# Two stacked graph layers: where the output transposes, residual adds and layer-norm steps of batches 0 to 6 are placed

## What was changed

In output units 2 to 7 (`done` is the unit's batch less 2) TensorE turns the finished result of batch `done` into PSUM bank 5 at tile 3, and waits for the add before `turn` of tile 4 writes the bank. VectorE adds at tile 4 (behind `mask` of tile 6), sums at tile 5, centres at tile 6, and takes the variance in the next unit's tile 1. POOL squares at the end of its share of the unit. Batches 6 and 7 stay behind the last unit, with squares on ScalarE, and the scaling of all batches.

```diff
--- before.py
+++ after.py
@@ -182,7 +182,9 @@
         cat = sb("cat", [P, HEADS, N])
 
 
-        squares = [w.rearrange("p a n -> p (a n)").rearrange("p (b t f) -> p b t f", b=B // 2, f=F) for w in (masked[:], probs[:, 0:2])]
+        def square(b):
+
+            return w_heads[:, 0:T // 2, :].rearrange("p a (i f) -> p (a i) f", f=F).unsqueeze(1)
         ps = ctx.enter_context(nc.psum_tensor("ps", [P, 8, HALF], FP32))
 
         def pair_in(q):
@@ -512,7 +514,7 @@
                 act.wait_ge(s("h_t"), b + 1)
                 act.activation(x2[:, b], ps[:, 7, :].bitcast(FP16), ACT.Copy).then_inc(s("h_x2"), 1)
 
-            def unit(v, first=False, last=False, out_unit=False, h_batch=None, prev_out=None, next_out=None, back=None):
+            def unit(v, first=False, last=False, out_unit=False, h_batch=None, prev_out=None, next_out=None, back=None, done=None):
                 prev_out = out_unit if prev_out is None else prev_out
                 for t in range(T):
                     if t == 4 and back is not None:
@@ -571,18 +573,19 @@
             unit(v0, out_unit=True, prev_out=False, back=1)
             unit(v0 + 1, out_unit=True, h_batch=B - 1, back=2)
             for b in range(2, B - 1):
-                unit(v0 + b, out_unit=True, back=b + 1)
-            unit(v0 + B - 1, last=True, out_unit=True)
+                unit(v0 + b, out_unit=True, back=b + 1, done=b - 2)
+            unit(v0 + B - 1, last=True, out_unit=True, done=B - 3)
             take_sum(v0 + B - 1, 0)
             take_sum(v0 + B - 1, 1)
             take_proj(v0 + B - 1, True)
             act.wait_ge(s("probs"), 8 * (v0 + B) + 2)
             act.wait_ge(s("pT"), 4 * (v0 + B))
-            for half in range(2):
-                act.wait_ge(s("ln1_centred"), half + 1)
-                act.activation(squares[half], x1[:, 4 * half:4 * half + 4], ACT.Square).then_inc(s("ln1_square"), 1)
-                act.wait_ge(s("ln1_var"), half + 1)
-                var = ln_var[:, 4 * T * half:4 * T * half + 4 * T]
+            for b in (B - 2, B - 1):
+                act.wait_ge(s("ln1_centred"), b + 1)
+                act.wait_ge(s("ln1_var"), b)
+                act.activation(square(b), x1[:, b:b + 1], ACT.Square).then_inc(s("ln1_square"), 1)
+                act.wait_ge(s("ln1_var"), b + 1)
+                var = ln_var[:, 0:T * b + T] if b == B - 2 else ln_var[:, T * b:T * b + T]
                 act.activation(var, var, ACT.Sqrt).then_inc(s("ln1_sqrt"), 1)
 
 
@@ -900,7 +903,14 @@
                 if part == 3:
                     last.then_inc(s("h_made"), 2)
 
-            def unit(v, first=False, last=False, out_unit=False, h_batch=None, prev_out=None, next_out=None, back=None):
+            def output(b, bank):
+
+                pe.wait_ge(s("cat"), 2 * (B * HEADS + b) + 4)
+                for t in range(T):
+                    last_t = nc.tensor.transpose(ps[:, bank, t * F:t * F + F], cat[0:F, b, t * P:t * P + P], ident[0:F, 0:F])
+                last_t.then_inc(s("zo"), 1)
+
+            def unit(v, first=False, last=False, out_unit=False, h_batch=None, prev_out=None, next_out=None, back=None, done=None):
                 o = out_unit
                 prev_out = o if prev_out is None else prev_out
                 next_out = o if next_out is None else next_out
@@ -923,6 +933,8 @@
                     if t >= BY_DMA:
                         if t == BY_DMA and h_batch is not None:
                             pe.wait_ge(s("h_lo"), 2 * h_batch + 2)
+                        if t == BY_DMA and done is not None:
+                            pe.wait_ge(s("x1_done"), done + 1)
                         turn(v, t)
                     if t == 0 and not last:
                         pe.wait_ge(s("y_out"), 2 * v + 2)
@@ -932,6 +944,9 @@
                     if t == 2 and not last:
                         pe.wait_ge(s("y_out"), 2 * v + 3)
                         make_y(v + 1, 1, next_out)
+                    if t == 3 and done is not None:
+                        pe.wait_ge(s("copied_b"), 4 * v)
+                        output(done, 5)
                     if t == 3 and back is not None:
                         pe.wait_ge(s("y_out"), 2 * v + 4)
                         for m in range(T):
@@ -994,32 +1009,20 @@
             unit(v0, out_unit=True, prev_out=False, back=1)
             unit(v0 + 1, out_unit=True, h_batch=B - 1, back=2)
             for b in range(2, B - 1):
-                unit(v0 + b, out_unit=True, back=b + 1)
-            unit(v0 + B - 1, last=True, out_unit=True)
-
-            def output(b):
-                pe.wait_ge(s("cat"), 2 * (v0 + b) + 4)
-                if b >= 2:
-                    pe.wait_ge(s("x1_done"), b - 1)
-                for t in range(T):
-                    last_t = nc.tensor.transpose(ps[:, b % 2, t * F:t * F + F], cat[0:F, b, t * P:t * P + P], ident[0:F, 0:F])
-                last_t.then_inc(s("zo"), 1)
+                unit(v0 + b, out_unit=True, back=b + 1, done=b - 2)
+            unit(v0 + B - 1, last=True, out_unit=True, done=B - 3)
 
             v = v0 + B - 1
             weigh(v, 0, 2, True)
             weigh(v, 0, 3, True)
             pe.wait_ge(s("masked"), 8 * v + 9)
-            output(0)
-            output(1)
+            output(B - 2, 0)
             for part in range(4):
                 weigh(v, 1, part, True)
             pe.wait_ge(s("z"), v + 1)
             repeat_inverse(v)
-            output(2)
-            output(3)
             project(v, True)
-            for b in range(4, B):
-                output(b)
+            output(B - 1, 1)
             pe.wait_ge(s("z"), v + 2)
 
 
@@ -1424,7 +1427,27 @@
                 high, low = [ax[w, q, half] if isinstance(q, int) else ax[w, bass.ds(q, 1), half].squeeze(1) for w in (slice(0, F), slice(F, P))]
                 nc.vector.scalar_tensor_tensor(low, ps[cc * F:cc * F + F, 4, :], h_inv[0:F, :], high, ALU.mult, ALU.subtract).then_inc(s("h_lo"), 1)
 
-            def unit(v, first=False, last=False, out_unit=False, h_batch=None, prev_out=None, next_out=None, back=None):
+            def stats(w, first_b, n):
+                return w[:, T * first_b:T * first_b + T * n].rearrange("p (b t) -> p b t", t=T)
+
+            def add_output(b, bank):
+                dve.wait_ge(s("zo"), b + 1)
+                nc.vector.tensor_tensor(x1[:, b], x1[:, b], ps[:, bank, :].rearrange("p (t f) -> p t f", f=F), ALU.add).then_inc(s("x1_done"), 1)
+
+            def mean_of(b):
+                dve.wait_ge(s("x1_done"), b + 1)
+                link(nc.vector.tensor_reduce(stats(ln_mean, b, 1), x1[:, b:b + 1], axis=AX.X, op=ALU.add))
+                link(nc.vector.tensor_scalar(stats(ln_mean, b, 1), stats(ln_mean, b, 1), 1.0 / F, None, ALU.mult))
+
+            def centre_of(b):
+                nc.vector.tensor_tensor(x1[:, b:b + 1], x1[:, b:b + 1], stats(ln_mean, b, 1).unsqueeze(3).to_broadcast([P, 1, T, F]), ALU.subtract).then_inc(s("ln1_centred"), 1)
+
+            def variance_of(b):
+                dve.wait_ge(s("ln1_square"), b + 1)
+                link(nc.vector.tensor_reduce(stats(ln_var, b, 1), square(b), axis=AX.X, op=ALU.add))
+                nc.vector.tensor_scalar(stats(ln_var, b, 1), stats(ln_var, b, 1), 1.0 / F, EPS, ALU.mult, ALU.add).then_inc(s("ln1_var"), 1)
+
+            def unit(v, first=False, last=False, out_unit=False, h_batch=None, prev_out=None, next_out=None, back=None, done=None):
                 for t in range(T):
                     if t == 4 and h_batch is not None:
                         take_h(h_batch, 0)
@@ -1449,8 +1472,16 @@
                         invert(v - 1, 1)
                     if t == 3 and not last:
                         take_y_low(v + 1, 1)
+                    if t == 4 and done is not None:
+                        add_output(done, 5)
                     if t >= BY_DMA:
                         copy(v, t)
+                    if t == 5 and done is not None:
+                        mean_of(done)
+                    if t == 6 and done is not None:
+                        centre_of(done)
+                    if t == 1 and done is not None and done > 0:
+                        variance_of(done - 1)
                     if t == 4 and not first:
                         normalise(v - 1)
                     if t == 5:
@@ -1498,51 +1529,43 @@
             unit(v0, out_unit=True, prev_out=False, back=1)
             unit(v0 + 1, out_unit=True, h_batch=B - 1, back=2)
             for b in range(2, B - 1):
-                unit(v0 + b, out_unit=True, back=b + 1)
-            unit(v0 + B - 1, last=True, out_unit=True)
-
-
-            def add_output(b):
-                dve.wait_ge(s("zo"), b + 1)
-                nc.vector.tensor_tensor(x1[:, b], x1[:, b], ps[:, b % 2, :].rearrange("p (t f) -> p t f", f=F), ALU.add).then_inc(s("x1_done"), 1)
-
-            def stats(w, half):
-                return w[:, 4 * T * half:4 * T * half + 4 * T].rearrange("p (b t) -> p b t", t=T)
-
```

(54 more changed lines are left out.)

## The computation

```python
def _layernorm(x, axis=-1, eps=1e-05):
    m = jnp.mean(x, axis=axis, keepdims=True)
    v = jnp.var(x, axis=axis, keepdims=True)
    return (x - m) / jnp.sqrt(v + eps)

def gat_layer(x, graph, W, b):
    h = x @ W
    s = jnp.einsum('bnd,bmd->bnm', h, h) * graph
    s = jnp.where(s == 0.0, NEG_INF, s)
    a = jax.nn.softmax(s, axis=2)
    return jnp.einsum('bnm,bmd->bnd', a, h) + b
...
out = leaky_relu(gat_layer(leaky_relu(cat), graph, W_out, b_out))   # 8 batches, 1024 nodes, 64 features
x = _layernorm(x + out)
```

## Baseline

| what | value |
|---|---|
| time, median of 3 (range) | 2122.21 us (2117.36 to 2123.9) |
| the profiled execution's own time / its span | 2125.12 / 2123.1 us |
| busy share PE / DVE / ACT / POOL | 88% / 73% / 71% / 67% |
| mean granted TensorE clock | 0.959 of full |
| period of an output unit (start of `d_hi` tile 0: 2018.72, 2040.86, 2063.00) | 22.14 us |
| behind the last `leaky` (ends 2094.23): sum over 4 batches (L226), subtraction (L228), sum of squares (L233) | 2.27, 2.29, 2.28 us |
| the same place: scaling of two pairs (L1519), reciprocal (L1515) of 32 columns, square of 4 batches on ScalarE (L583) | 2.36, 0.35, 1.91 us |
| 8 output transposes (L1005) on TensorE, by the chain of waits at 2099.71 | 1.10 us |
| POOL `cat` tensor_tensor over 128x512 (L1621) | 1.27 us |
| last output store (L286) | ends with the span at 2123.1 |

### Its profile

How to read it: one execution, slowest core, us unless ns; L and a number is a source line. 1 busy time by engine, 2 the same in 40 slices (tenths; PEclk the granted TensorE clock), 3 DMA queues, 4 the chain that set the end, 5 groups by cost and what they waited for, 6 DMA issues and landing times.

```text
span 2123.1 us, 40546 instructions
## 1 busy us (share of the span) xinstructions
PE 1857.8 (88%) x10439; PEld 982.1 (46%) x10446; DVE 1551.9 (73%) x2831; ACT 1512.8 (71%) x2262; POOL 1414.8 (67%) x964
## 2 busy tenths in 40 slices
PE   7887666289999999999999999999999999999994
PEld 5443222144544554454455455445445545554552
DVE  4558997777776776777677677777767777776776
ACT  3214444278887887888788788878878887887883
POOL 0117997248786776878677677767867776786672
PEclk9979998689999999999999999999999999999997
DMA  8000000045544544544454454545445454454553
GB/s 211 28 0 1 0 0 1 10 80 95 102 86 79 112 81 79 105 93 94 79 104 84 79 109 84 104 79 95 91 78 108 84 105 88 84 105 76 94 90 70
DMA packets 635430, 166.97 MB, mean 79 GB/s; under 512 B 631920, under 2 KB 633200, under 8 KB 635376
## 3 DMA queue, kind: packets, MB, share of 16 engines
q1 hardware_dynamic: 629824, 165.10, 40.8%
q10 hardware_dynamic: 5552, 1.20, 0.4%
HBM read 13.13 MB, written 2.10 MB: 7 GB/s over the span
## 4 chain that ended last, share of the span: by engine, by line
PE 64%; DVE 15%; issue 9%; POOL 6%; ACT 2%; SPq 1%; DMA 1%; DVEq 1%; POOLq 0%; ACTq 0%
PE ps L827 18%; PE ps L840 13%; PE ps L857 11%; DVE masked L1372 7%; PE ps L862 6%; PE ps L879 4%; PE ps L898 3%; PE ps L639 2%; DVE y_lo L1418 2%; POOL adjT L1581 2%; POOL tmp_d L1577 2%; PE ps L869 2%; POOL d_lo L1626 2%; PE ps L887 1%; DVE osum L1397 1%
## 5 line engine op out<-in xcount | busy, mean ns | idle before, releaser
L1372 DVE CUSTOM_DVE_ANT_0 masked<-ps,adj_mask,cur_scale 128x1024 f32<-128x1024 f32 x576 | 737.1, 1280 | 210.6 <-PE ps L827 201.8
L1626 POOL TENSOR_TENSOR d_lo<-probs,d_hi 128x1024 f16<-128x1024 f32 x288 | 615.2, 2137 | 51.7 <-ACT d_hi L463 51.6
L1618 POOL TENSOR_SCALAR zm<-zc 128x512 f32<-128x512 f32 x142 | 272.5, 1919 | 371.1 <-ACT zc L491 318.0
L827 PE MATMUL ps<-ax,y_hi 128*128 (+1 forms) x1152 | 349.6, 385 | 1.1 <-ACT ax L545 1.1
L827 PE MATMUL ps<-ax,y_lo 128*128 (+1 forms) x1152 | 345.7, 382 | 0.0
L454 ACT ACTIVATE probs<-masked,shift 128x1024 f32<-128x1024 f32 x288 | 331.1, 1150 | 13.7 <-DVE shift L1376 2.3
L454 ACT ACTIVATE probs<-masked,neg_max 128x1024 f32<-128x1024 f32 x288 | 329.8, 1145 | 0.2
L840 PE MATMUL ps<-ident,probs 128*128 128x128 f32 x2304 | 307.0, 277 | 19.9 <-DVE ax L1425 14.9
L463 ACT ACTIVATE d_hi<-probs 128x1024 f16<-128x1024 f32 x288 | 304.4, 1057 | 20.3
L840 PEld LDWEIGHTS ps<-ident,probs 128*128 128x128 f32 x2304 | 268.1, 143 | 96.4 <-DVE pt L1384 24.1
L471 ACT ACTIVATE pt<-ps 128x512 f32<-128x512 f32 x288 | 171.3, 595 | 161.0 <-PE ps L840 160.8
(11 more groups left out here) (258 smaller groups left out, 2469.3 us busy)
## 6 DMA issues: line engine op xcount, KB each, us to landing
pt_hi<-d_hi SPq DMA_TRANSPOSE x288, 3.3
pt_lo<-d_lo SPq DMA_TRANSPOSE x288, 3.3
adjT<-in_adjT SPq DMA_DIRECT2D x8, 512.0 KB, 7.2
tmp_d<-in_adj SPq DMA_DIRECT2D x8, 512.0 KB, 3.4
x_nat<-in_x SPq DMA_DIRECT2D x8, 256.0 KB, 7.8
out<-x SPq DMA_DIRECT2D x4, 512.0 KB, 4.5
mask_t<-in_HT SPq DMA_DIRECT2D x2, 256.0 KB, 4.5
w_all<-in_WhT ACTq DMA_DIRECT2D x2, 256.0 KB, 6.2
```

The lines of the kernel that those rows point to most:

```text
L827: last = nc.tensor.matmul(ps[:, 2 * (t % 2) + c, :], at(y, v % 2, slice(t * P, t * P + P)), at(ax, batch_of(v, out_unit), slice(c * HALF, ...
L1372: nc.vector.tensor_tensor_reduce(out=masked[:, t % 2, :], in0=ps[:, 2 * (t % 2):2 * (t % 2) + 2, :].rearrange("p a b -> p (a b)"), in1=adj ...
L1618: g.tensor_scalar(zm[:], zc[:, cc, :], 0.0, -0.99, ALU.min, ALU.mult).then_inc(s("zm"), 1)
L1626: g.tensor_tensor(d_lo[:, t, :], probs[:, t, :], d_hi[:, t, :], ALU.subtract).then_inc(s("d_lo"), 1)
```

## On the chip

About level: a run takes 0.48% more time than it did.

The changed kernel takes 2132.82 us (median of 7 runs, 2129.45 to 2135.93). In the same series the kernel before takes 2123.9 us (7 runs, 2117.36 to 2125.76). The ratio is 1.0048, with a 95% interval of 1.0035 to 1.0061: slower by about 0.5%. The profiled execution of the changed kernel took 2130.14 us, with a span of 2127.8 us.

What follows compares the result with a forecast made beforehand. TensorE was taken to bound the second half of each output unit. Terms: 2122.2 + 16 (units of batches 2 to 6) + 3.6 (last unit) - 13.2 (tail) = 2128.6, rounded up to 2129 us; range 2120 to 2135 us.

Steps and rivals of the forecast that it cites:

- The stall is 2.6 us, less 0.2 us given back by the next turn: Tile 4 of output units: TensorE's turn waits for mask and add, starting about 2033.0 instead of 2030.46.
- The variance and the transposes cost 0.7 us more, semaphores 0.1 us: Units of batches 2 to 6: variance delays low y, eight transposes fill the gap; 3.2 us a unit with stall.
- The last unit costs 3.6 us: Last output unit: same stall about 1.8 us, batch 6's output ahead of the weighing's second half 1.8 us more.
- The tail saves 13.2 us: VectorE after the last leaky: 10.1 us against 23.3, including 1.4 us waiting for ScalarE.
- POOL's squares fit into its idle time: POOL in the output units: its added squares fit into idle time; no cost was put in the sum.
- It ends faster if the stall is mostly absorbed: Tile 4 stall: units paced by ScalarE and VectorE in first half give time back; 2116 us at 1 us a unit.

## Review

### Why the prediction was right, and what it had wrong

**The main cause.** The changed kernel is slower because, in each of six output units, TensorE's turn of tile 4 waits for a residual add that VectorE makes only behind the mask of tile 6. TensorE stands idle 2.13 us there (2.41 us in the last unit), and its clock falls to half behind three of the six gaps. With the add alone moved ahead of that mask, and all work kept, the kernel took 2113.0 us in place of 2132.8 us, where the kernel before takes 2123.9 us. With the wait for the mask alone put into the kernel before, and no work added, it took 2132.5 us. So the loss was the place of one wait: the change saves 14.65 us behind the last leaky, and the wait, with the clock falls behind it, spends more than that (2132.8 - 2113.0 = 19.8 us).

**The prediction said slower, 2129 us, between 2120 and 2135; measured were 2132.8 us.** Point by point:

- *The stall is 2.6 us, less 0.2 us given back by the next turn.* Right in mechanism, a little too large. From the start of h's transposes to the turn of tile 4 it was 1.32 us before (2029.14 to 2030.46) and 3.61 us after (2011.13 to 2014.74): 2.29 us more, of which 0.16 us come back before the next turn. The estimate put 0.25 us too much between the mask, the add and the release: the starts and durations that it named add up to 2032.77 (2030.80 + 1.28 + 0.69), and it went on with 2033.0.
- *The variance and the transposes cost 0.7 us more, semaphores 0.1 us.* Too large. With the stall gone the unit is 22.57 us against 22.14: 0.43 us. Together a unit costs 2.54 us and not 3.2 us.
- *The clock.* It was not in the sum, and it made up for that. The falls in the output units cost 1.67 us each (26.35 against 24.68 us), two of them in the units of batches 3 and 5 and one in the last unit. So the units of batches 2 to 6 cost 13.49 + 2.11 = 15.6 us in the profiled execution, against 16 forecast, by two errors that cancel: that this term came out is luck. The Trainium skill, "TensorE: Matmul & The Clock Gate", section "HAM oscillation — how this bites in real kernels", describes a kernel whose clock falls again behind each wait for a DMA. Here the waits are for VectorE, and the trace agrees only in part: a fall followed three of six of them.
- *The last unit costs 3.6 us, half of it the stall and half the output of batch 6 ahead of the weighing.* Too small: 2.29 + 2.97 = 5.3 us. The second part was seen in kind; TensorE idled 2.49 us there, waiting for POOL. With the add moved ahead of the mask, and no clock fall in this unit, the same stretch was only 1.30 us longer than before (13.35 against 12.05 us), so 1.67 of the 2.97 us go with the clock fall, which the sum did not have.
- *The tail saves 13.2 us.* It saved 14.65 us behind the start of the last leaky and lost 1.11 us ahead of it, where the variance of batch 6 waits for ScalarE's square: 13.5 us.
- *POOL's squares fit into its idle time.* True of their time on POOL, and not the whole story. Doubling them cost 6.4 us, and cutting them to one element cost 3.9 us. Both act through a VectorE step of 8 columns, 0.17 us when alone, that took 1.35 to 1.83 us when it met POOL's low parts and ended with them. In the changed kernel it takes 0.23 to 0.25 us in four units and 1.40 us in the last. Part of the 6.4 us is clock falls, five in the output units in place of three. With the double squares kept and this step moved behind the units the kernel took 2128.5 us against 2139.2 us.
- *It ends faster if the stall is mostly absorbed.* It was not absorbed. The wait alone lengthened each unit by 1.5 us, its full size less what the next turn gives back, because from tile 4 on TensorE is the engine that the unit waits for.
- *The total.* It was measured 3.8 us above the forecast. Of these 1.7 us are the kernel before itself, 2122.2 us when the forecast was made and 2123.9 us in the series of the result; the change cost 8.9 us and 6.8 us were forecast.

What stays open: how many clock falls an execution has. The changed kernel's profiled execution was 2.7 us below its median, which would be one or two falls of 1.67 us, but the other executions have no trace. What decides whether a gap is followed by a fall is not shown either.

### What to carry to other kernels

When work is moved from a tail into a loop, look first at the wait that returns its buffer: the borrowed bank has to be free before the engine that paces the loop wants it again, and the instruction that frees it belongs ahead of the long one in its queue, in idle time that the timeline already shows (1.72 us here). A saving of 14.65 us was real, and one misplaced instruction of 0.69 us spent it; moved by one place it left the kernel 10.9 us faster than before. If an experiment with less work comes out slower, look for a tiny instruction whose duration changed and see what ends with it.

### What the runs showed of the hardware that was not expected

- A VectorE tensor_scalar of 128x8 fp32, SBUF to SBUF, takes 0.17 us alone. Beside POOL's tensor_tensor over 128x1024 it took 1.35, 1.40 and 1.83 us and ended with it, within 0.03 us. The 128x512 sum ahead of it kept its 0.68 us during the same POOL instruction, as did a 128x1 tensor_scalar (0.15 us) and a 128x4 reciprocal (0.17 us). The Trainium skill, "SBUF — State Buffer", section "Who interferes with whom", says that VectorE and GpSimd share a pair of ports, that a tensor_scalar can take both of VectorE's port pairs, and that the one that comes second blocks for the whole instruction, while a tensor_reduce does not contend. The 8-column step and the sum agree with this.
- TensorE's granted clock fell to 0.50 behind idle times of 2.13 us (2.41 in the last unit) that came once in 24.7 us, in three of six units. Such gaps brought five falls with the squares made twice, two with the small step moved out as well, and gaps of 1.53 us in the same place brought none. The length of the gap does not settle it: with the wait alone a gap of 2.17 us in the last unit brought no fall, and with the squares cut to one element two falls, at 1987.6 and 2042.2, stood ahead of that unit's 2.13 us gap and behind a gap of 1.75 us, in which TensorE waited for the low part of y (`y_lo`). A fall cost 1.66 to 1.68 us of a unit in three of the kernels. With the squares cut it was 1.26 us once, and 2.23 us where the clock stayed low from 2042 to 2049.
